# One more PSUM evacuation on ScalarE in the first aggregation of a graph network

### What is the reference?

```python
def _L0_gnn_ref(x, edge_index, edge_attrs, W1_w, W1_b):
    n = x.shape[0]
    from_, to_ = (edge_index[0], edge_index[1])
    deg = segment_sum(ones, to_, num_segments=n)
    deg_inv = where(deg > 0, 1.0 / sqrt(deg), 0.0)
    norm = deg_inv[from_] * deg_inv[to_]
    x_i = x[from_]
    x_j = x[to_]
    m_j = norm[:, None] * (x_j + x_j * x_i @ W1_w.T + W1_b)
    out = segment_sum(m_j, to_, num_segments=n)
    return where(out >= 0, out, NEG_SLOPE * out)

h = maximum(_layernorm(x), 0.0)
x = x + _L0_gnn_ref(h, ...)
h = maximum(_layernorm(x), 0.0)
x = x + _L1_gnn_ref(h, ...)      # two SAGE convolutions over the same edges
```

### What does the change do?

For the 50 dense blocks of the first aggregation, ScalarE waits for the block's last product, copies all 388 columns of bank 2 to a new SBUF tile `sums_out`, and increments `s_free`. VectorE's `take` waits for this copy and reads `sums_out` in its three operations; it no longer increments `s_free` there. The gathered tiles (bank 3) and the two later aggregations keep their path. ScalarE's copy of block g-2 stands at the start of slot g, ahead of the slot's evictions, and it also waits until VectorE has finished with the block before (`s_u`). To make room, a few SBUF tiles move.

```diff
-        L_COLS = HOTS * LATE_HOT_COLS + 3200
+        L_COLS = HOTS * LATE_HOT_COLS + 3200 + W0 - P
...
+        sums_out = part(W0)
...
+            def sums_leave(j):
+
+                r = at(0, j - 2)
+                if r is not None and order[0][r] < GROUPS:
+                    g = order[0][r]
+                    act.wait_ge(s_agg, g + 1)
+                    if g:
+                        act.wait_ge(s_u, order[0].index(g - 1) + 1)
+                    act.activation(sums_out, bank(2, 0, W0), ACT.Copy).then_inc(s_free, 1)
+
...
                 for g in range(GROUPS):
                     here = units_of[g]
                     j = 2 * g - 2
+                    if g >= 2:
+                        sums_leave(j + 1)
                     for e, q in enumerate(here):
...
                         if e == 0 and g >= 2:
                             act.wait_ge(s_counts[g % 2], 16 * (g // 2))
-                            act.wait_ge(s_agg, g - 1)
                         evict(q, g % 2)
...
                 def tick(nth, j):
+                    if nth == 0 and j >= 2 * GROUPS:
+                        sums_leave(j)
                     products_out(nth, j)
...
+                sums_leave(2 * GROUPS - 1)
                 for g in range(PIECES):
                     if not by_vector[g]:
                         cast_piece(g)
...
                 if t < STEPS[nth]:
                     s = dense_at[nth].index(t)
-                    b = 2 if nth == 0 else (steps_before[nth] + s) % 2
+                    of = sums_out if nth == 0 else bank((steps_before[nth] + s) % 2, 0, ROWS)
                     dve.wait_ge(s_agg, steps_before[nth] + s + 1)
+                    if nth == 0:
+                        dve.wait_ge(s_free, s + 1)
                 else:
                     i = tail_order[nth].index(t - GROUPS)
-                    b = 3 if nth == 0 else 2 + i % 2
+                    of = bank(3, 0, W0) if nth == 0 else bank(2 + i % 2, 0, PAIR)
...
                 if nth == 0:
-                    then(dve.tensor_reduce(agg, bank(b, 0, PARTS * P).rearrange("p (k f) -> p f k", k=PARTS), AX.X, ALU.add))
+                    then(dve.tensor_reduce(agg, of[:, 0:PARTS * P].rearrange("p (k f) -> p f k", k=PARTS), AX.X, ALU.add))
...
-                dve.sem_inc(s_free if t < STEPS[nth] else s_freet, 1)
+                if nth or t >= GROUPS:
+                    dve.sem_inc(s_free if t < STEPS[nth] else s_freet, 1)
```

More of the change, by code:

```diff
@@ L321, in program @@
         ident = sb("ident", [P, P])
-        ones_r = sb("ones_r", [P, P])
         iota_w = sb("iota_w", [P, P])
@@ L328, in program @@
         dinv = sb("dinv", [P, tiles])
-        s0 = sb("s0", [P, tiles])
-        s0b = sb("s0b", [P, tiles])
         flags_i = sb("flags_i", [1, 2], I32)
@@ L425, in program @@
         tri = part(P)
+        ones_r = part(P)
         rows_a, rows_b = (part(P) for _ in range(2))
@@ L449, in program @@
         WHOLE = iters // 16 * 16
-        place = [A_L + HOTS * LATE_HOT_COLS - (3 + 2 + DEEP) * P]
+        place = [A_L + HOTS * LATE_HOT_COLS - (3 + 2 + DEEP + 1) * P - 2 * tiles]
+        s0, s0b = (part(tiles) for _ in range(2))
         x1 = part(3, P)
@@ L455, in program @@
         xin = part(DEEP, P)
+        v = part(P)
         tin = part(DEEP, P)
@@ L458, in program @@
         u = part(2, P)
-        v = part(P)
+        sums_out = part(W0)
         h = part(2, P)
@@ L936, in general_tensor @@
                     for t in range(tiles):
-                        m = pe.matmul(bank(7, t, t + 1), f_row[:, t * P:(t + 1) * P], ones_r[0:1, 0:1], start=True, stop=True, skip_group_check=True)
+                        m = pe.matmul(bank(7, t, t + 1), f_row[:, t * P:(t + 1) * P], ident[0:1, 0:1], start=True, stop=True, skip_group_check=True)
                     m.then_inc(s_fs0ps, 1)
@@ L1434, in _ @@
             pool.memset(tri, 1.0).then_inc(s_const, 1)
-            pool.memset(ones_r[:, :], 1.0)
+            pool.memset(ones_r, 1.0)
             pool.memset(step_on, 0.0)
@@ L1563, in _ @@
             pe.matmul(bank(1, 0, tiles), tri, hist, start=True, stop=True)
-            pe.matmul(bank(2, 0, tiles), ones_r[:, :], hist, start=True, stop=True).then_inc(s_prepared_pe, 1)
+            pe.matmul(bank(2, 0, tiles), ones_r, hist, start=True, stop=True).then_inc(s_prepared_pe, 1)
             pe.wait_ge(s_w, 8 * 16)
@@ L2087, in take @@
                     s = dense_at[nth].index(t)
-                    b = 2 if nth == 0 else (steps_before[nth] + s) % 2
+                    of = sums_out if nth == 0 else bank((steps_before[nth] + s) % 2, 0, ROWS)
                     dve.wait_ge(s_agg, steps_before[nth] + s + 1)
+                    if nth == 0:
+                        dve.wait_ge(s_free, s + 1)
                 else:
                     i = tail_order[nth].index(t - GROUPS)
-                    b = 3 if nth == 0 else 2 + i % 2
+                    of = bank(3, 0, W0) if nth == 0 else bank(2 + i % 2, 0, PAIR)
                     dve.wait_ge(s_tail, subs_before[nth] + sub_order[nth].index(subs_of[t - GROUPS][-1]) + 1)
                 if nth == 0:
-                    dve.tensor_reduce(s0[:, t:t + 1], bank(b, PARTS * P, PARTS * P + 3), AX.X, ALU.add)
+                    dve.tensor_reduce(s0[:, t:t + 1], of[:, PARTS * P:PARTS * P + 3], AX.X, ALU.add)
                 if nth == 0 and t < GROUPS:
-                    dve.tensor_tensor(agrees[:, t:t + 1], bank(b, W0 - 1, W0), degree[:, t:t + 1], ALU.is_equal)
+                    dve.tensor_tensor(agrees[:, t:t + 1], of[:, W0 - 1:W0], degree[:, t:t + 1], ALU.is_equal)
                 if nth == 1 and t in built_in[1].values():
-                    dve.tensor_tensor(agrees[:, t:t + 1], bank(b, PAIR, PAIR + 1), degree[:, t:t + 1], ALU.is_equal)
+                    dve.tensor_tensor(agrees[:, t:t + 1], of[:, PAIR:PAIR + 1], degree[:, t:t + 1], ALU.is_equal)
                 if n:
@@ L2102, in take @@
                 if nth == 0:
-                    then(dve.tensor_reduce(agg, bank(b, 0, PARTS * P).rearrange("p (k f) -> p f k", k=PARTS), AX.X, ALU.add))
+                    then(dve.tensor_reduce(agg, of[:, 0:PARTS * P].rearrange("p (k f) -> p f k", k=PARTS), AX.X, ALU.add))
                 else:
-                    then(dve.tensor_reduce(agg, bank(b, 0, PAIR).rearrange("p (k f) -> p f k", k=2), AX.X, ALU.add))
-                dve.sem_inc(s_free if t < STEPS[nth] else s_freet, 1)
+                    then(dve.tensor_reduce(agg, of[:, 0:PAIR].rearrange("p (k f) -> p f k", k=2), AX.X, ALU.add))
+                if nth or t >= GROUPS:
+                    dve.sem_inc(s_free if t < STEPS[nth] else s_freet, 1)
                 dve.wait_ge(s_tin[i3 % DEEP], 16 * (i3 // DEEP + 1))
```

### What does the profiler show before the change?

The page is one execution under the profiler, slowest core; times in us unless marked ns, Lnnn a source line. Parts: engine busy times, 40 slices in busy tenths (PEclk is TensorE's granted clock), DMA queues, the critical chain, the costliest instruction groups (busy, mean ns, idle before and its releaser), DMA issues.

```text
span 3602.7 us, 74727 instructions
## 1 busy us (share of the span) xinstructions
PE 3270.7 (91%) x26412; PEld 2793.6 (78%) x26412; DVE 2773.5 (77%) x7631; ACT 2201.0 (61%) x4235; POOL 2554.1 (71%) x2533
## 2 busy tenths in 40 slices
PE   0059899999999999999899999999998999999998
PEld 0045566666666666666699999999998999999998
DVE  5789898988888888878467777777775777777776
ACT  1423466666666666656477777777775555555554
POOL 7616877777767777777377777766774777777775
PEclk9979999999999999999999999999999999999999
DMA  7362355555555555555877777777779777777775
GB/s 202 84 154 84 114 146 155 154 159 154 166 160 158 159 171 159 160 157 158 280 241 252 256 253 246 245 247 248 250 250 303 252 254 251 250 255 253 249 248 185
DMA packets 521514, 731.27 MB, mean 203 GB/s; under 512 B 68718, under 2 KB 459603, under 8 KB 520635
## 3 DMA queue, kind: packets, MB, share of 16 engines
q1 hardware_dynamic: 347010, 406.66, 34.6%
q0 software_dynamic: 116048, 284.86, 27.2%
q10 hardware_dynamic: 58080, 34.88, 3.3%
HBM read 552.54 MB, written 174.54 MB: 202 GB/s over the span
## 4 chain that ended last, share of the span: by engine, by line
PE 65%; POOL 18%; DVE 7%; issue 6%; DMA 4%; ACT 0%; SPq 0%; ACTq 0%; DVEq 0%; POOLq 0%
PE ps L1736 48%; POOL arena L1501 9%; PE ps L1700 7%; PE ps L1641 6%; POOL ring_r L1501 5%; POOL arena L1476 3%; DVE arena L2026 2%; DVE arena L2031 2%; PE ps L1676 2%; DMA ring_r<-parts,arena 2%; DMA table<-arena 1%; DMA arena<-parts,arena 1%; PE ps L1666 0%; PE ps L1654 0%; DMA Xr<-parts 0%
## 5 line engine op out<-in xcount | busy, mean ns | idle before, releaser
L1501 POOL DMA_INDIRECT ring_r<-parts,arena x1322 | 1305.3, 987 | 546.8 <-issue 373.5
L1736 PE MATMUL ps<-Xr,cast_r 128*128 128x256 f32 (+1 forms) x12544 | 1646.5, 286 | 12.4 <-DMA Xr<-parts 10.2
L1736 PEld LDWEIGHTS ps<-Xr,cast_r 128*128 128x128 f32 x12544 | 1550.8, 190 | 22.2 <-issue 10.9
L1284 ACT ACTIVATE arena<-ps 128x392 fp8e3<-128x392 f32 x2048 | 989.8, 498 | 607.3 <-PE ps L1700 590.9
L1400 ACT ACTIVATE cast_r<-arena 128x896 fp32r<-128x896 fp8e3 x1024 | 957.9, 951 | 592.6 <-PE ps L1736 581.2
L1501 POOL DMA_INDIRECT arena<-parts,arena x984 | 1071.7, 1089 | 313.9 <-issue 295.4
L1736 PE MATMUL ps<-arena 128*128 128x388 bf16 x4900 | 1121.6, 328 | 31.4 <-DVEq L2106 30.6
L1700 PE MATMUL ps<-arena 128*128 128x196 bf16 (+1 forms) x5550 | 1031.3, 238 | 35.2 <-DVE arena L2031 25.9
L2026 DVE TENSOR_TENSOR arena<-arena 128x384 bf16<-128x384 bf16 (+4 forms) x1618 | 566.6, 383 | 145.4 <-PE ps L1700 138.6
L1700 PEld LDWEIGHTS ps<-arena 128*128 128x128 bf16 x5550 | 497.2, 100 | 224.5 <-DVE arena L2031 42.9
L2031 DVE TENSOR_TENSOR arena<-arena 128x588 bf16<-128x588 bf16 (+4 forms) x1618 | 662.0, 442 | 0.0
(11 more groups left out here) (191 smaller groups left out, 1729.3 us busy)
## 6 DMA issues: line engine op xcount, KB each, us to landing
arena<-counts SPq DMA_DIRECT2D x97, 1568.0 KB
counts<-arena SPq DMA_DIRECT2D x50, 1568.0 KB
arena<-counts_late SPq DMA_DIRECT2D x27, 1568.0 KB
Xr<-parts SPq DMA_DIRECT2D x28, 896.0 KB, 12.2
counts_late<-arena SPq DMA_DIRECT2D x112, 196.0 KB
ring_r<-parts,arena POOLq DMA_INDIRECT x1322
arena<-table SPq DMA_DIRECT2D x294, 64.0 KB
arena<-parts,arena POOLq DMA_INDIRECT x984
```

The lines of the kernel that those rows point to most:

```text
L1284: act.activation(to, ps[:, unit_bank(q), 0:(b - a) * tiles].rearrange("p (n a) -> p a n", n=b - a), ACT.Copy, saturate=False).then_inc(s_e ...
L1501: pool.indirect_dma_start(to, None, parts_of[nth], bass.IndirectOffsetOnAxis(ap=tail_idx[:, i, first + c:first + c + 1], axis=0)).then_inc ...
L1736: m = pe.matmul(bank(b, 0, w), counts_of, rows_of, start=e == 0, stop=e == tiles - 1, skip_group_check=True)
```

### How long did it take before?

| what | value |
|---|---|
| median of three runs | 3610.66 us |
| the profiled execution's own time | 3604.5 us |
| its span | 3602.7 us |
| TensorE (PE) busy over the span | 3270.7 us, 91% |
| VectorE (DVE) busy | 2773.5 us, 77% |
| ScalarE (ACT) busy | 2201.0 us, 61% |
| GpSimd (POOL) busy | 2554.1 us, 71% |
| granted TensorE clock, mean | 0.982 |
| first aggregation | about 340 to 1730 us of the span |

### What was expected?

TensorE and GpSimd's gathers were taken to bound the first aggregation in turns: of 25 us saved at bank 2 some 15 remain, less 3 for evictions, so 12 us of gain and 3599 us, range 3586 to 3611.

### Faster or slower?

About level: a run takes 0.43% more time than it did.

The changed kernel takes 3622.85 us (median of 8 runs, 3621.83 to 3625.39); the kernel before, run beside it, takes 3607.28 us (8 runs, 3604.06 to 3611.24). The ratio is 1.0043, with a 95% interval of 1.0032 to 1.0054. So the change costs about 15.6 us, where 12 us of gain were forecast. The profiled execution has a span of 3620.1 us, against 3602.7 us.

A forecast was written before the change was run, and what follows sets the result against it.

The forecast's parts named there:

- TensorE and the gathers bound the stage in turns: First aggregation, up to about 1545 us: the chain alternates between TensorE and the gathers; TensorE waits 23.4 us for gathers.
- GpSimd is almost full: First aggregation, 1400 us: 1057 us of gathers and 285 us of issue gaps leave GpSimd 58 us.
- cap the gain: First aggregation: the gathers let some 15 of TensorE's 25 us count, less 3 us for evictions: 12 us.
- 25 of these 29.8 us would go: Bank 2, 23 of 49 boundaries: TensorE's waits for VectorE total 29.8 us, of which 25 us should go.
- priced at 0.50 us: ScalarE's copy of 388 columns takes about the 0.50 us of its 392-column eviction; 50 copies add 25 us on ScalarE.
- 3 us for evictions that it delays: ScalarE's 50 copies make some evictions late, where visits follow fastest, costing an estimated 3 us of TensorE time.
- strongest counter-case: Copy delays evictions and one-hots at every boundary, 25 us on TensorE's path, gain capped at 15: 3621 us; slower, chance 0.07.
- VectorE would wait half a microsecond longer: VectorE, where early at a boundary, waits half a microsecond longer; 1167 us busy of 1400 us leaves it slack.
- The step that failed: First aggregation: a faster TensorE shortens the gathers' run by at most 18.4 us of ring-slot waits; some 15 us remain.
- 1057 us of GpSimd's work as given: First aggregation: GpSimd's gathers take 1057 us of 1400 us; no change of this was forecast.
- longer waits for gathers: First aggregation: what TensorE saves beyond the ring-slot waits turns into longer TensorE waits for gathers, 23.4 us before.

### Why was the prediction wrong?

**The main cause.** In the first aggregation GpSimd's gathers (indirect DMAs that fetch rows for TensorE) follow each other with issue gaps of 0.3 us and little else between them, and the change made them longer. VectorE builds one-hot matrices with bf16 `tensor_tensor` from two SBUF inputs, and a gather that starts inside an unbroken row of such instructions may wait for the row's end. The change moved VectorE's work, so that there were 12 rows of 16 instructions instead of 1. Leaving out the long gathers up to 430 us of the span, which both kernels have alike, 12 gathers instead of 4 took over 2 us, and all 984 gathers took 1088.9 us instead of 1071.7 us. With 3.4 us less of waits for free slots of the ring that they fill and 1.0 us more of issue gaps this makes 14.8 us of the 17.4 us between the two profiled executions; the medians differ by 15.6 us. Two pairs of runs bear this out. With one gather of nearly every group left out, so that GpSimd had time to spare, the same change made the kernel 22.7 us faster (3585.36 to 3562.7 us). With a one-column memset on VectorE between the halves of its one-hots, which breaks the rows, the gathers took 1000.8 us in the kernel before and 1004.1 us in the changed one, and the change made the kernel 6.2 us faster (3595.99 to 3589.8 us).

**What bounds the stage.** The prediction said that TensorE and the gathers bound the stage in turns, and that GpSimd is almost full. Both were right. This was used to cap the gain, and not asked further: an engine with 58 us to spare in 1400 us is where a small disturbance costs.

**TensorE's waits at bank 2.** All dense blocks sum into this PSUM bank, and TensorE waited for VectorE to read it. The prediction said that 25 of these 29.8 us would go. All went: no wait for VectorE is left there between 350 and 1750 us. By the records of the kernel before, from about 780 us on, VectorE's read began 2.8 us behind the block's last product at one boundary and 0.5 us at the next, in turns; earlier most reads began 2.4 to 2.6 us behind it. At the first kind TensorE's first product moved from 3.7 us to about 2.2 us behind that last product; at the second kind it stayed at 2.0 us.

**The copy on ScalarE.** It was priced at 0.50 us and measured at 0.49 us. The prediction also booked 3 us for evictions that it delays (ScalarE's copies out of the banks in which TensorE builds the counts). They hardly show: TensorE's products for the counts waited 1.7 us for evictions, against 1.1 us before. The prediction's strongest counter-case, a loss through evictions and VectorE's one-hots on TensorE's path, named the right sign and size (3621 us) for the wrong reason. The two runs with a gather of nearly every group left out refute it, for the copies were all there and the change gained 22.7 us.

**VectorE's wait.** The prediction said that VectorE would wait half a microsecond longer where it is early, and that it has the slack. It waited 14.8 us for the copy, 18 times, 0.8 us each. With fewer gathers the same waits did not keep the kernel from gaining. What was missed is that a shift of VectorE's order is also a shift of the moments at which the gathers can get through. With VectorE's sum of a block put one group of one-hots later the gathers were back at 1079 ns each (1107 in the changed kernel, 1089 before), and the kernel at 1.0014 (1.0003 to 1.0024) of the kernel before, instead of 1.0043. With the bank freed by VectorE again they took 1086 ns, but the kernel 1.0027 (1.0007 to 1.0047). Whether VectorE's wait or TensorE's early release did more is open.

**The step that failed.** The prediction said that a faster TensorE can shorten the gathers' run by at most the 18.4 us that GpSimd waited for ring slots, and booked 15 us of it; it took the 1057 us of GpSimd's work as given. Both terms were wrong. The ring waits fell only from 18.4 to 15.0 us, so 3.4 us came, since one wait makes up most of them (10.8 us before, 9.6 us after) and it stayed. And GpSimd's work grew by 17.2 us, a term that the sum put at nothing. The rest of TensorE's saving turned into longer waits for gathers, 23.4 to 48.7 us, as forecast in kind. The range of 3586 to 3611 us left no room for a change of the gathers' own durations, though the trace of before already had gathers from 0.94 to 16.6 us.

**TensorE's clock isn't the cause.** After a long stand for a gather the granted clock was at half, 1.2 GHz, for a while. The windows of the changed kernel before a stand of 7.05 us, after it, and later (us, PE, PEld, DVE, ACT, POOL busy, clock, DMA share, GB/s):

```profile
1360.00:1372.00 12.00, 12.00 (x88) 8.26 (x86) 8.71 (x32) 7.39 (x20) 9.26 (x10) 1.00 0.46 113
1379.00:1385.00 6.00, 5.88 (x23) 3.68 (x24) 1.38 (x4) 2.26 (x5) 4.48 (x6) 0.50 0.29 76
1386.00:1396.00 10.00, 10.00 (x75) 6.83 (x73) 9.26 (x35) 6.53 (x18) 7.82 (x8) 1.00 0.42 100
```

By the records there were six such stands of over 6 us in this stage, against three before, and TensorE's busy time grew from 3270.7 to 3280.3 us. Still, runs of the changed kernel with mean clocks of 0.978 and 0.989 took 3621.99 and 3621.83 us, so the lower clock did not cost time here. That a slower TensorE only waits less for the gathers would explain it, but no run shows it.

### What carries over to other kernels?

Ask for the engine that paces the stage before pricing a wait on another one; here a wait of TensorE was taken away while GpSimd was nearly full, and it came back as a wait for GpSimd's gathers. Where GpSimd issues indirect DMAs while VectorE runs instructions with two SBUF inputs back to back, take the gathers' duration as something that VectorE's order sets: look at its spread, not at its mean alone, and break the rows with a short instruction of another kind. The change itself was sound: once the rows were broken, it paid 6.2 us.

### What did the runs show of the hardware?

- Some 1500 one-column memsets of 59 ns on VectorE made the kernel before 0.47% faster (0.9953, 0.9936 to 0.997), by letting 984 gathers through earlier: 1017 ns each instead of 1089 ns, 1.6 us at most instead of 16.6 us.
- A gather that VectorE holds up ends about 0.8 us after the one-hot instruction behind which it gets through, whether it was held for 0.5 us or for 2.4 us; a free one takes 0.95 us. It can lose to several instructions in a row: nine ended while a gather of 3.59 us was held.
- A reduction of 384 columns to 128 took 0.59 us from SBUF (the new copy) and 0.55 us from PSUM, in the same kernel: the copy to SBUF doesn't make VectorE's part shorter.
